# Attention value products in column groups, set-up steps moved, and a new order of the work

**Trace summary.** The page is one execution under the profiler, slowest core; times in us unless marked ns, Lnnn a source line. Parts: engine busy times, 40 slices in busy tenths (PEclk is TensorE's granted clock), DMA queues, the critical chain, the costliest instruction groups (busy, mean ns, idle before and its releaser), DMA issues.

```text
span 552.0 us, 8986 instructions
## 1 busy us (share of the span) xinstructions
PE 478.6 (87%) x2883; PEld 370.6 (67%) x2883; DVE 430.9 (78%) x1781; ACT 264.7 (48%) x549; POOL 117.0 (21%) x198
## 2 busy tenths in 40 slices
PE   4386586799999999999999999999999999736971
PEld 3154234598975989848987985689878989514760
DVE  4378988885625787886797988899898789998667
ACT  4441466575456465564538456534474544411040
POOL 4522003122020031003015210310222331232021
PEclk9998595699999999999999999999999999956996
DMA  7900770002100004000003000000000000000000
GB/s 182 173 2 0 222 220 0 2 1 39 21 2 2 1 1 58 4 1 1 2 0 51 9 4 1 2 20 0 2 2 1 2 20 1 1 1 0 21 0 19
DMA packets 16176, 15.03 MB, mean 27 GB/s; under 512 B 1210, under 2 KB 14274, under 8 KB 16130
## 3 DMA queue, kind: packets, MB, share of 16 engines
q1 hardware_dynamic: 16130, 14.47, 11.7%
HBM read 9.15 MB, written 1.05 MB: 18 GB/s over the span
## 4 chain that ended last, share of the span: by engine, by line
PE 70%; DVE 22%; ACT 3%; issue 3%; POOL 2%; DMA 1%; DVEq 0%; POOLq 0%; ACTq 0%
PE moe_h L910 20%; PE moe_y L922 20%; PE side L865 5%; PE side L970 3%; PE side L980 2%; PE side L958 2%; DVE area L1394 2%; PE moe_h L932 2%; PE side L1001 2%; PE side L772 2%; DVE TOP L1384 1%; PE side L944 1%; PE side L989 1%; PE side L834 1%; PE side L1023 1%
## 5 line engine op out<-in xcount | busy, mean ns | idle before, releaser
L1132 ACT ACTIVATE HT<-moe_h,W 128x256 f32<-128x256 f32 x256 | 115.5, 473 | 104.0 <-PE moe_h L910 103.8
L910 PE MATMUL moe_h<-xnT_moe,W 128*128 128x256 f32 x512 | 138.0, 387 | 0.8 <-ACT HT L1132 0.7
L922 PEld LDWEIGHTS moe_y<-W,HT 128*128 128x128 f32 x1024 | 131.3, 192 | 8.8 <-issue 3.2
L922 PE MATMUL moe_y<-W,HT 128*128 128x128 f32 x1024 | 134.9, 276 | 0.0
L910 PEld LDWEIGHTS moe_h<-xnT_moe,W 128*128 128x128 f32 x512 | 88.3, 193 | 17.8 <-issue 7.2
L1370 DVE SCALAR_TENSOR_TENSOR X<-moe_y,RW,X 128x128 f32<-128x128 f32 x128 | 38.9, 346 | 8.1 <-PE moe_y L922 7.1
L865 PE MATMUL side<-PT,VP 128*72 128x512 f32 x80 | 43.1, 625 | 1.2 <-ACT PT L1112 1.2
L1394 DVE MATCH_REPLACE8 area<-TOP,area 128x77 f32<-128x77 f32 x192 | 40.9, 230 | 0.0
L932 PE MATMUL moe_h<-W 128*128 128x256 f32 x112 | 31.7, 436 | 0.0
L1384 DVE MAX8 TOP<-area 128x8 f32<-128x77 f32 x192 | 31.5, 230 | 0.0
L1704 POOL TENSOR_TENSOR area<-area 128x128 f32<-128x128 f32 x16 | 7.4, 463 | 110.3 <-ACT area L1155 110.3
(11 more groups left out here) (323 smaller groups left out, 851.8 us busy)
## 6 DMA issues: line engine op xcount, KB each, us to landing
W<-in_w SPq DMA_DIRECT2D x8, 512.0 KB, 7.7
QA<-Q SPq DMA_DIRECT2D x24, 128.0 KB, 4.4
X<-in_x SPq DMA_DIRECT2D x4, 256.0 KB, 6.5
KM<-area SPq DMA_DIRECT2D x6, 160.0 KB, 5.9
out_dram<-FO SPq DMA_DIRECT2D x3, 256.0 KB, 2.3
V<-in_vpack SPq DMA_DIRECT2D x1, 579.0 KB, 7.7
area<-in_r2pack SPq DMA_DIRECT2D x1, 576.0 KB, 8.0
area<-in_gpack SPq DMA_DIRECT2D x1, 576.0 KB, 8.5
```

Source lines behind the costliest of these rows:

```text
L910: pe.matmul(moe_h[n % 2][:, 0:HS], W1[:, e, c * P:(c + 1) * P], xnT_moe[:, b % 2, h * HS:(h + 1) * HS], start=True, stop=True).then_inc(mo ...
L922: mm = pe.matmul(moe_y[m % 2][:, t * P:(t + 1) * P], HT[:, m % 2, c, t * P:(t + 1) * P], W2[:, e, c, :], start=(c == 0), stop=(c == HC - 1))
L1132: act.activation(HT[:, m % 2, c, :], moe_h[n % 2][:, 0:HS], ACT.Relu, bias=wc("b1")[:, e * HC + c:e * HC + c + 1]).then_inc(moe_h_ready, 1)
```

**Old kernel.**

| | before |
|---|---|
| median of the timed runs | 553.52 us |
| the profiled execution, its span | 553.78 us, 552.0 us |
| busy: TensorE, VectorE, ScalarE, GpSimd | 478.6, 430.9, 264.7, 117.0 us |
| chain that ended last: TensorE, VectorE, ScalarE | 70%, 22%, 3% |
| chain at 23.17 us: zeroing of the key rows (VectorE), then at 25.39 us their ones (ScalarE) | 2.20 us, 4.40 us |
| 440 to 505 us: TensorE, VectorE busy of 65 us | 49.47, 59.43 us |
| 505 to 552 us: TensorE, VectorE busy of 47 us | 29.92, 30.33 us |

**Computes.**

```python
x = x + xattn0(norm(x))      # q, k, v = ...; softmax(q k^T * s) v @ Wo + bo; 16 heads, 77 keys
x = x + experts(norm(x))     # relu(x @ W1[e] + b1[e]) @ W2[e] + b2[e], 8 experts, 2 weighted
x = x + xattn1(norm(x))      # top-32 scores of 4 heads, mean weights, FiLM, filter by FFT, FFN
x = x + int8_product(norm(x), rhs)

def xattn0(...):
    attn = softmax(einsum('bhqd,bhkd->bhqk', q, k) * SCALE)
    return einsum('bhqk,bhkd->bhqd', attn, v) @ Wo + bo
```

**Change tried.** The ten value products of a batch become four rounds. In a round for whole tiles, four heads' pairs write 32 output rows each, side by side in the array (`tile_position`), once with values (`VR`, `VP`) and once with ones (`ZL`, `ZP`), so that the sums arrive already spread; a round for the rests works on 32 rows and 32 columns at a time. The product that spread the sums and ScalarE's copies before it are gone, five exponentiated tiles are kept instead of two, and the value matrices of all batches are placed once. The features of the attention output are permuted to match (`wo`, `bv` at the host side of the layout).

```diff
 def head_steps(b):
-    for h in range(SC + 1):
-        if h < SC:
-            out.append(("score", b, h))
-        if h >= 1:
-            out.append(("pv", b, h - 1))
...
+    for g in range(2):
+        for n in range(NG):
+            out.append(("score", b, g * NG + n))
+            if g == 1 and n == 0:
+                out.append(("pv", b, 1))
+        out.append(("pv", b, 2 * g))
+    out += [("pv", b, 3), ("attn_sum", b, 0), ("attn_sum", b, 1), ("o_proj", b, 0), ...
-NPT = 2
+NPT = NG
+ROUNDS = 4
 # TensorE
                 if kind == "pv":
-                    mm = pe.matmul(dst[0:GROWS, :], VP[:, g, n, :], PT[:, i % NPT, :], start=(n == 0), stop=(n == NG - 1))
...
+                    for n, vr in enumerate((ZL, VR)):
+                        dst = side[FILL[("pv", b, 0, n)][0]]
+                        for q in range(NM):
+                            c = slice(32 * q, 32 * q + 32)
+                            if rest:
+                                mm = pe.matmul(dst[c, :], vr[c, b, g, :] if n else vr[c, g, :], PT[c, NM, :], start=False, stop=(g == 1), tile_position=(32 * q, 32 * q))
+                            else:
+                                mm = pe.matmul(dst[c, :], VP[:, b, g, q, :] if n else ZP[:, g, :], PT[:, q, :], start=(g == 0), stop=False,
+                                               tile_position=(0, 32 * q))
-                if kind == "attn_norm":
...
-                        mm = pe.matmul(dst[64 * g:64 * g + 64, :], cc("spread")[64:GROWS, :], ZR[g][64:GROWS, :],
-                                       start=True, stop=True)
 # VectorE
-                    dve.reciprocal(OT[:], src[:]).then_inc(read, 1)
-                    emptied(dve, kind, b, i)
-                    dve.tensor_tensor(OT[:], OT[:], OV[:], ALU.mult).then_inc(ot_ready, 1)
+                    if i == 0:
+                        dve.reciprocal(OT[:], src[:]).then_inc(read, 1)
+                    else:
+                        emptied(dve, "pv", b, 0, 0)
+                        dve.tensor_tensor(OT[:], OT[:], src[:], ALU.mult).then_inc(read, 1)
```

```diff
+def key_steps():
+    return [("k_split", 0, 0), ("ones", 0, 0)]
 # SyncE
-            sp.dma_start(R2, r2pack.to_broadcast((P, R2N))).then_inc(r_in, 16)
+            sp.dma_start(R2[:, 0:R2_ALL], r2pack[:, 0:R2_ALL].to_broadcast((P, R2_ALL))).then_inc(r_in, 16)
+            sp.dma_start(R2[0:1, R2_ALL:R2N], r2pack[:, R2_ALL:R2N]).then_inc(r_in, 16)
+            sp.dma_start(G, gpack).then_inc(g_in, 16)
...
-            sp.dma_start(V[:], vpack).then_inc(v_in, 16)
-            sp.dma_start(G, gpack).then_inc(v_in, 16)
...
+                    sp.dma_start(V[:], vpack).then_inc(v_in, 16)
 # VectorE, kgen_ang (kgen_rot alike, one pass fewer)
-                    gelem(("x1", i), dve.tensor_scalar(G1b[:], G1a[:], cc("cosoff"), None, ALU.add))
-                    gelem(("x2", i), dve.tensor_scalar(G2a[:, :, 0:CA], G1b[:], ROUND, ROUND, ALU.add, ALU.subtract))
-                    gelem(("x", i), dve.tensor_tensor(G1b[:], G1b[:], G2a[:, :, 0:CA], ALU.subtract))
...
+                    dve.tensor_scalar(G1b[:], G1a[:], cc("cosoff"), ROUND, ALU.add, ALU.add).then_inc(g_dve, 1)
...
+                    dve.scalar_tensor_tensor(G1b[:], G1b[:], ROUND, G1a[:], ALU.subtract, ALU.subtract).then_inc(g_dve, 1)
```

```diff
+def summed(b, t):
+    return b == LAST and t >= HT_
+        def on_act(i, b):
+            return i in ("ffn", "quant") and b == LAST - 1
 # TensorE, am_T
+                    if summed(b, i):
+                        for h in range(H1):
+                            mm = pe.matmul(dst[0:NK, 0:P], TE[:, i % 2, h, :], ident, start=(h == 0), stop=(h == H1 - 1))
 # ScalarE
+                    for t in range(T):
+                        ins = act.activation(normed(i, b)[:, t, :], src[:, t, :], ACT.Identity, bias=nb[i][:, t:t + 1],
+                                             scale=rstd[i][:, t:t + 1])
...
+                if kind == "topw" and summed(b, i):
+                    for h in range(H1):
+                        ins = act.activation(TE[:, n % 2, h, :], TE[:, n % 2, h, :], ACT.Copy, scale=TZ[:, n % 2, 2, h:h + 1])
 ORDER = """
-S H2 S H5 K H2 K W2 F2 W2 F W2 F W6 F H3 K H K2 H2 W K H2 K H18 K8 H W K H2 K H2 K3 H E10 ...
+S H M H S H2 K H W8 K F H2 F4 M H4 K6 H K2 H K H4 K H10 K8 W K H5 W5 K H E2 H E2 H K E3 ...
 """
```

More of the change, by code:

```diff
@@ L171, in tail_steps, with plain_until @@
     return [("dft", b, 0), ("spectrum", b, 0)] + half_steps(b, 0)
+def summed(b, t):
+    return b == LAST and t >= HT_
+def plain_until(n):
+    return sum(not summed(m // T, m % T) for m in range(n))
 def half_of(b, i):
@@ L242, in needed @@
         return [first] + ([former] if former is not None else [("spectrum", b, 0)])
+    if kind == "k_split":
+        return [("setup_k", 0, 0)]
     if kind == "smax":
-        return [("q_split", b, 1)]
+        return [("q_split", b, 1)] + ([("k_split", 0, 0)] if b == 0 else [])
     if kind == "q_proj" and b == 0:
         return [former, ("setup_k", 0, 0)]
+    if kind == "kgen_base" and i == 0:
+        return [("setup_v", 0, 0), ("k_split", 0, 0)]
     if kind == "v_place":
-        return [("pv", b - 1, SC - 1)] if b >= 1 else [("setup_v", 0, 0)]
+        return [("setup_v", 0, 0)]
     if kind == "x_bo":
-        return [("v_place", b, 0), ("ln_apply", b, "attn")]
+        return [former, ("ln_apply", b, "attn")]
     if kind == "attn_sum":
-        return [("pv", b, NG * (i + 1) - 1)]
+        return [("pv", b, ROUNDS - 1)] if i == 0 else [former]
     if kind == "smax_T":
@@ L255, in needed @@
     if kind == "score":
-        return [("smax_T", b, 0)] + ([("pv", b, i - NPT)] if i >= NPT else [])
+        return [("smax_T", b, 0), ("ones", 0, 0)] + ([("pv", b, round_of(i - NPT))] if i >= NPT else [])
     if kind == "pv":
-        return [("score", b, i), ("v_place", b, 0)]
+        return [("score", b, NG * (i // 2) + (NM - 1 if i % 2 == 0 else NM)), ("v_place", 0, 0)] + ([former] if i >= 1 else [])
     if kind == "norm_T" and i == "moe" and b >= 2:
@@ L333, in streams @@
         "K": kernel_steps(),
+        "M": key_steps(),
         "W": warm_steps(),
@@ L385, in place_fills @@
             take((kind, b, i, n))
-        if kind == "pv" and i % NG == 0:
-            held.add(take(("pv", b, 0, i // NG)))
+        if kind == "pv" and i == 0:
+            for g in range(2):
+                held.add(take(("pv", b, 0, g)))
         if kind == "attn_sum":
@@ L496, in recurrent_layers @@
         rstd = {k: sb("rstd_" + k, [P, T]) for k in LN_KINDS}
+        nb = {k: sb("nb_" + k, [P, T]) for k in ("ffn", "quant")}
         xn_head, xn_tail = sb("xn_head", [P, T, D]), sb("xn_tail", [P, T, D])
@@ L506, in recurrent_layers @@
         KM = sb("KM", [P, HP, B, KW], BF16)
-        VS = sb("VS", [P, 2, B, D])
-        VP = sb("VP", [P, 2, NG, GROWS])
+        VP = sb("VP", [P, B, 2, NM, 32])
+        VR = sb("VR", [P, B, 2, 32])
+        ZP = sb("ZP", [P, 2, 32])
+        ZL = sb("ZL", [P, 2, 32])
         bo2 = sb("bo2", [P, D])
@@ L602, in recurrent_layers @@
         K3 = view("first", [P, 3, B, KW], BF16)
+        VS = view("first", [P, B, D])
         bvb = view("first", [P, P])
@@ L634, in recurrent_layers @@
         ln_out = {k: sem("ln_out_" + k) for k in LN_KINDS}
+        ln_nb = {k: sem("ln_nb_" + k) for k in ("ffn", "quant")}
         text_r = {k: sem("text_r_" + k) for k in TEXT}
@@ L642, in recurrent_layers @@
             "moe_h_full", "moe_h_ready", "moe_y_full", "moe_y_read"))
-        top_max, top_rep, top_diff, top_exp, top_sel, top_z, top_zi, top_w, top_acc = (sem(n) for n in (
-            "top_max", "top_rep", "top_diff", "top_exp", "top_sel", "top_z", "top_zi", "top_w", "top_acc"))
-        n4_ready, ot_ready = sem("n4_ready"), sem("ot_ready")
+        top_max, top_rep, top_diff, top_exp, top_sel, top_z, top_zi, top_w, top_acc, top_scaled = (sem(n) for n in (
+            "top_max", "top_rep", "top_diff", "top_exp", "top_sel", "top_z", "top_zi", "top_w", "top_acc", "top_scaled"))
+        n4_ready = sem("n4_ready")
         film_mul, xm_ready = sem("film_mul"), sem("xm_ready")
@@ L685, in setup_used, with pv_used @@
                 emptied(eng, "setup_rhs", 0, 0, n)
+        def on_act(i, b):
+            return i in ("ffn", "quant") and b == LAST - 1
         def normed(kind, b):
             return xn_text[:, b % 2] if kind in TEXT else xnorm[norm_of(kind)][:]
[L691 to L695, removed]
+        def pv_used(eng, b, k):
+            if k == ROUNDS - 1:
+                for g in range(2):
+                    bank, m = FILL[("pv", b, 0, g)]
+                    eng.wait_ge(side_full[bank], m + 1)
             else:
-                eng.wait_ge(pv_done, b * (SC - 2) + h + 1 - h // NG)
+                eng.wait_ge(pv_done, b * (ROUNDS - 1) + k + 1)
         block = ctx.enter_context(nc.Block())
@@ L867, in _ @@
-                if kind == "attn_norm":
-                    dst, full = free_for(pe, kind, b, i)
```

(90 more changed lines are left out.)

170 lines of the change are left out of this document (76 added, 94 removed).

**After the run.** New time over old: 0.9675, so faster.

The changed kernel takes 536.14 us, the median of four runs (535.31 to 537.05), beside 553.92 us for the kernel before: a ratio of 0.9675 with a 95% interval of 0.9636 to 0.9713. That is about 18 us by the ratio.

A forecast was written before the change was run, and what follows sets the result against it. The prediction took VectorE as nearly full in the filter set-up, TensorE as full from 250 to 440 us, then VectorE as fuller to 505 us. Savings of 9, 9 and 3 us, 21 us, from 553.5 gave 532 us, range 520 to 546.

The forecast's parts named there:

- the start: Set-up before the first expert product: shorter filter passes, key rows' zeros and ones off the chain, shorter first normalisation; 9 us less.
- TensorE's work: First attention's value products and normalisation: 3 us less per batch, some 9 us for three batches where TensorE is full.
- the end: Work after the experts: weight applications (2.6 us) and layer norm applications leave VectorE; counted as 3 us less.
- the filter's passes: Filter set-up on VectorE: each of four blocks loses a 0.69 us rounding pass, angles about 0.85 us; some 6 us.
- eight sets of four products: New first attention, each batch: four rounds of two sets at 1.02 us each, about 8 us, replacing some 11 us.
- The spreading pair: Old first attention's normalising pair on TensorE, two 64-column groups: priced at about 0.64 us of overlapped records.
- The rival of column groups that run one after the other: First attention: 32 products of 1.02 us replace some 11 us per batch, kernel about 640 us; chance of slower 0.07.
- the ones of the key rows leaving the chain: Set-up: 2.20 us zeroing of key rows and 4.40 us of ones can leave the chain that ended last.
- the shorter normalisation: First batch's attention, before the experts: its normalisation gets shorter, counted within the 9 us for the start, no size alone.
- eight applications of weights and eight of layer norms: After the experts: eight weight applications of 0.32 us, 2.6 us, and eight layer norm applications leave VectorE; 3 us counted.
- the middle: Stretch where TensorE is full: its attention work 3 us shorter per batch, some 9 us for three batches.

**Why the prediction was right, term by term.**

The prediction gave 532 us with a range of 520 to 546; 536.14 us was measured. It summed three terms from 553.5 us: 9 us at the start, 9 us of TensorE's work in the stretch where TensorE is full, and 3 us at the end.

The main cause of the measured gain is twofold: TensorE's attention work got shorter while a re-made table (the list `ORDER` that fixes the order of all work) kept TensorE full, which gave 7.5 of the 16.7 us between the profiled executions, and the set-up reached the first expert product 8.6 us sooner. The first part is shown by four combinations of products and table, timed from the first to the last expert product: old products in the old table 365.4 us, new products in the old table 371.4, old products in the new table 379.8, both new 357.9. Neither the filter's passes nor the end has a part in it: with either put back as before the stretch is again 357.9 us. Neither half pays alone: the kernel before with only the new attention was 1% slower than before (interval 0.7 to 1.3%), and the changed kernel with the old attention 1.8% slower than before.

TensorE's work. The prediction took eight sets of four products, at the 1.02 us of one full product each, for each batch in place of some 11 us, 3 us less and 9 us for three batches, from the sight that two float32 column groups started together. Measured: four groups do run side by side, and TensorE's busy time in the expert stretch fell by 7.9 us. Both prices of the prediction are high, since a record's time reaches into the next one's: from start to start an old product cost 0.85 to 0.92 us and a new set 0.88 to 0.97 us. The spreading pair, read as 0.64 us, held TensorE for 1.0 us, as each product has two records. These errors cancel in part: from start to start the attention's products of a batch take 2.3 us less, 7 us for three batches, in place of 9. The rival of column groups that run one after the other, at about 640 us, did not come true. What the prediction did not say is that this work is only won if the order of the list is made anew: with the new attention in the old table TensorE idled 8.4 us of the stretch (0.8 before) and its mean granted clock fell from 1.00 to 0.98. The right number needed both halves, and the prediction priced one.

The start. The prediction counted 6 us for the filter's passes, the ones of the key rows leaving the chain, and the shorter normalisation, together 9 us; 8.6 us was measured. That the total came out so close is in part luck, for its parts do not add. With the filter's old passes put back into the changed kernel the first expert product came 9.3 us later. With the set-up's steps put back to their old places the experts got going 8.0 us later. In the kernel before, moving only the zeros and ones brought 1.6 us at that mark, though it let the filter start 7.4 us sooner, and the new attention alone brought 3.0 us. Each engine works its list in order, so after the zeros and ones had moved, TensorE's order, with 24 warming products ahead of the attention's scores, took up most of what VectorE had gained. The passes were worth more than their own time because the ten warming products behind them, 4.48 us in the changed kernel, took 6.45 us at a granted clock of 0.64.

The end. The prediction counted 3 us, for eight applications of weights and eight of layer norms that leave VectorE; the end stretch got 0.6 us shorter, and yet putting the old end back into the changed kernel costs 5.1 us there (541.64 us in all, ratio 0.9740 against 0.9675). VectorE's busy time after the last expert product tells why: 65.0 us before, 67.1 us in the changed kernel with the old end, 63.1 us in the changed kernel. The new table leaves VectorE 2.1 us more to do at the end, and the moved weights and layer norms took 4.1 us off it. The 2.1 us are the table's order and not a result of the shorter stretches ahead of it: with the old products in the new table the expert stretch was 21.9 us longer, and VectorE had 63.0 us left, the same as in the changed kernel. Of the 5.1 us, 2.3 us are there when the film product of the last tile ends, which is what the weights are for, and most of the rest is the clock: the transform of the last batch took 3.7 us at a granted clock of 1.00 with the new end and 5.8 us at 0.63 with the old. In the kernel before that transform took 3.7 us as well, so the new end only kept this clock and gained nothing by it.

So the term that was mis-sized is the end (3 us predicted, 0.6 us measured, for the reason just told); the middle gave 7.5 of 9 us.

What stays open: how much of the start belongs to which of the moved steps and loads. Putting back the passes or the steps' places each costs about all of the gain, and the kernel with the old places joins two tables with a wait of its own at the seam (3.1 us), so no share is given. The loads in their old order, and a table re-made for the new attention in the kernel before, were not tried.

**What to carry to other kernels.**

When engines work fixed lists, price a cheaper step together with the order around it: the same new attention made the expert stretch 6.0 us longer with one table and 21.9 us shorter with another. Undoing parts one at a time gives prices that do not add to the whole; cut the span at marks that all variants share and account for work, idle time and clock in each stretch. A new table can also leave more to one engine at the end (2.1 us of VectorE's work here), so look at what each engine still has to do after the last mark.

**What the runs showed of the hardware.**

Float32 products in four column groups of 32 took 1.04 to 1.06 us together, one full product 1.02 us (from start to start 0.88 to 0.97 us and 0.85 to 0.92 us); rounds on 32 rows and 32 columns cost the same as rounds on 128 rows. The Trainium skill, "TensorEngine Tiling (Array Packing)", Key Properties, says that tiles work independently and can load and multiply in parallel; this trace agrees, in float32 too.

Some of VectorE's passes stretched while GpSimd worked. In the changed kernel one merged rounding pass took 2.82 us, another 1.23:

```profile
68.98 2.82 DVE L1666 SCALAR_TENSOR_TENSOR area<-area 128x1024 f32<-128x1024 f32 x1
...
81.02 1.23 DVE L1666 SCALAR_TENSOR_TENSOR area<-area 128x1024 f32<-128x1024 f32 x1
```

and GpSimd's timeline for the first of them:

```profile
68.48 2.24 POOL L1826 TENSOR_TENSOR area<-area,C 128x1024 f32<-128x1024 f32 x1
```

GpSimd ends at 70.72 us and the pass at 71.80 us, 1.08 us later, a little less than its undisturbed time: by these times it hardly ran before GpSimd was done. The Trainium skill, "SBUF — State Buffer", Who interferes with whom, says that a VectorE instruction with two SBUF inputs contends with a GpSimd instruction that reads SBUF; the trace agrees. The layer norm ahead of the experts of the first batch took 3.70 us in the kernel before, beside GpSimd's two filter products, and 1.12 us in the changed kernel, where GpSimd's two had ended before it began (88.70 and 91.54 us).

Waits of TensorE cost more than themselves here: after 3.97 us idle, with the filter's old passes, a projection took 2.05 us instead of 1.13 (granted clock 0.64 over the next 8 us, against 1.00 after a wait of 0.38 us), and after TensorE's waits in the changed kernel with its end put back, a transform ran at a granted clock of 0.63, a mean between the levels of 1.2 and 2.4 GHz, and took 2.1 us more.
